# Products of zeros during the first loads, first-stage blocks in pairs, the branch ahead of the first gates, and the last convolution chunk in two halves

### What does this kernel compute?

```python
adj0 = adj - diag(adj)
edge = gru(adj0 @ x, x)                        # gates r, z, candidate n
for W, a in heads:                             # three heads
    hW = x @ W
    hp, hm = (adj0 > 0) @ hW, (adj0 < 0) @ hW
    e_plus  = leaky_relu([hp, hm] @ a)         # e_minus with hm, hp
    att = where(adj0 > 0, e_plus, -9e15); att = where(adj0 < 0, e_minus, att)
    support += softmax(att, axis=1) * adj0 @ hW / 3
node = gru(support, x)
x1 = layernorm(x + diag(adj) * (edge + node))
A = adj + I;  r = A.sum(1) ** -0.5
out = layernorm(x1 + (r[:, None] * A * r[None, :]) @ (x1 @ W.T + b))
```

### What does the change do?

Ten products of zeros are issued on TensorE before the first feature products, the head weights load from ScalarE's queue, the second chunk of features loads earlier, and the projections come four feature products later. The first-stage blocks are taken two at a time. The branch to the fast version is taken ahead of the first edge gates, and the order of gates, row sums and logarithm steps around it is new; some edge-gate steps move into the first blocks of the main loop. In every fourth block of the first chunk ScalarE clamps two heads instead of one. The last convolution chunk is summed as two halves in two banks. The final variance takes fewer steps, and the shift of the second group of rows is computed one piece later. Left out below: a semaphore's name, a wait that became unconditional, and the same moves in the general version.

```diff
@@ -29,6 +29,7 @@
...
 LEVELS = 10
+WARM_UP = 10
 STEP = 128.0
...
@@ -108,12 +109,14 @@
...
 CONV_BANKS = [3, 4, 5, 6]
-OUT_BANKS = [0, 1, 2, 7, 3]
+OUT_BANKS = [1, 2, 7, 3, 4]
+HALF = BANK // 2
 EARLY_CONV = 4
...
 GROUPS = [(0, 8), (8, 12), (12, 16)]
+SHIFT_BEHIND = [2, 4]
 VECTOR_TILES = 2
@@ -182,7 +185,7 @@
...
-    if b < NB:
+    if b < NB and b % 4 != 1:
         return HEADS - 1
...
@@ -409,12 +412,15 @@
...
             x_blocks = t["x"].rearrange("(b p) f -> p b f", p=P)
-            sp.dma_start(gatW[:, :, :], t["gat_W"].rearrange("h k f -> k h f")).then_inc(S["gat_in"], 16)
-            sp.dma_start(xT[:, 0:BANK], t["xT"][:, 0:BANK]).then_inc(xT_in[0], 16)
+            def load_features(c):
+                sp.dma_start(xT[:, c * BANK:(c + 1) * BANK], t["xT"][:, c * BANK:(c + 1) * BANK]).then_inc(xT_in[c], 16)
+
+            load_features(0)
+            load_features(1)
             for dst, src in prep_loads:
                 sp.dma_start(dst, src).then_inc(S["prep_in"], 16)
-            for c in range(1, NC):
-                sp.dma_start(xT[:, c * BANK:(c + 1) * BANK], t["xT"][:, c * BANK:(c + 1) * BANK]).then_inc(xT_in[c], 16)
+            load_features(2)
+            load_features(3)
             sp.dma_start(offdiag[:, :], t["offdiag"]).then_inc(S["offdiag_in"], 16)
...
@@ -713,25 +719,29 @@
...
+            act.dma_start(gatW[:, :, :], t["gat_W"].rearrange("h k f -> k h f")).then_inc(S["gat_in"], 16)
             for dst, src in const_loads:
                 act.dma_start(dst, src).then_inc(S["consts_in"], 16)
+            act.wait_ge(S["zeroed"], 1)
+            nc.scalar.activation(wa[:, 0:1], wa[:, 0:1], ACT.Copy)
             act.wait_ge(S["zeroed"], 3)
+
             def gat_rows(j):
...
-            for j in range(TPC):
+            for j in range(2 * TPC):
                 gat_rows(j)
...
                                  ps[:, 4, 0:6].rearrange("p (h s) -> p s h", s=2), ACT.Copy).then_inc(S["wa_ready"], 1)
-            for j in range(TPC, 2 * TPC):
+            for j in range(2 * TPC, 3 * TPC):
                 gat_rows(j)
...
             nc.scalar.activation(u_rows, ps[:, 5, :], ACT.Copy).then_inc(S["u_out"], 1)
-            for j in range(2 * TPC, NB):
+            for j in range(3 * TPC, NB):
                 gat_rows(j)
...
@@ -763,14 +773,14 @@
...
-            early_sums(0, 2)
             act.wait_ge(S["const_ready"], 3)
...
-            early_sums(2, 4)
-            act.wait_ge(S["ns_mm"], 1)
-            nc.scalar.activation(nsT[:, 0:BANK], ps[:, 0, :], ACT.Copy).then_inc(S["ns_early"], 1)
+            def first_rows_out():
+
+                act.wait_ge(S["ns_mm"], 1)
+                nc.scalar.activation(nsT[:, 0:BANK], ps[:, 0, :], ACT.Copy).then_inc(S["ns_early"], 1)
...
@@ -791,12 +801,6 @@
...
                 nc.scalar.activation(g_h[:, i % 2, :], g_r[:, i % 2, :], ACT.Tanh).then_inc(S["edge_cand"], 1)
-
-            early_sums(4, 5)
-            act.wait_ge(S["gate_ready"], 1)
-            edge_out(0)
-            edge_candidate(0)
-            early_sums(5, 8)
...
@@ -874,20 +878,29 @@
...
+                first_rows_out()
+                early_sums(0, 1)
+                act.wait_ge(S["gate_ready"], 1)
+                edge_out(0, "RHI")
+                early_sums(1, 2)
+                edge_candidate(0)
+                early_sums(2, 8)
                 sums_tile(12)
+                edge_out(0, "Z")
+                log_exp(0)
+                edge_out(1, "R")
+                log_exp(1)
+                edge_out(1, "HI")
+                lse_rows()
+                edge_out(1, "Z")
+                edge_candidate(1)
                 sums_tile(13)
-                edge_out(1, "R")
-                log_exp(0)
-                edge_out(1, "H")
-                log_exp(1)
-                edge_out(1, "IZ")
-                lse_rows()
-                edge_candidate(1)
-                edge_out(2)
+                edge_out(2, "RHI")
+                other_depths(0)
+                block_exp(0)
+                other_depths(1)
+                edge_out(2, "Z")
                 edge_candidate(2)
-                other_depths(0)
-                other_depths(1)
-                block_exp(0)
                 edge_out(3)
...
@@ -895,7 +908,7 @@
...
                         other_depths(b + LOOKAHEAD)
-                    if b == 3:
+                    if b == 5:
                         edge_candidate(3)
...
@@ -922,10 +935,9 @@
...
                 for n, (first, last) in enumerate(PIECES):
-                    c = first // TPC
-                    act.wait_ge(S["conv_out"], c + 1)
-                    nc.scalar.activation(outT[:, first * P:last * P],
-                                         ps[:, CONV_BANKS[c], first * P - c * BANK:last * P - c * BANK],
+                    act.wait_ge(S["conv_out"], n + 1)
+                    bank = CONV_BANKS[n] if n < NC else 0
+                    nc.scalar.activation(outT[:, first * P:last * P], ps[:, bank, 0:(last - first) * P],
                                          ACT.Copy).then_inc(S["outT_done"], 1)
...
@@ -1125,6 +1140,7 @@
...
+            V.memset(neg[:, 0, 0:BANK + P], 0.0).then_inc(S["warm_ready"], 1)
             V.memset(wa[:, :], 0.0).then_inc(S["zeroed"], 1)
...
@@ -1216,11 +1232,15 @@
...
-            def edge_mixed(i):
-
-                k, base, cols = i % 2, EDGE_OPS * i, slice(EDGE_CHUNKS[i] * BANK, (EDGE_CHUNKS[i] + 1) * BANK)
+            def edge_change(i):
+
+                k, cols = i % 2, slice(EDGE_CHUNKS[i] * BANK, (EDGE_CHUNKS[i] + 1) * BANK)
                 dve.wait_ge(S["edge_cand"], i + 1)
                 V.tensor_tensor(g_i[:, k, :], xT[:, cols], g_h[:, k, :], ALU.subtract).then_inc(S["edge_vec"], 1)
+
+            def edge_mixed(i):
+
+                k, base, cols = i % 2, EDGE_OPS * i, slice(EDGE_CHUNKS[i] * BANK, (EDGE_CHUNKS[i] + 1) * BANK)
                 dve.wait_ge(S["edge_read"], 4 * i + 4)
...
@@ -1228,9 +1248,6 @@
...
                                        op0=ALU.mult, op1=ALU.add).then_inc(S["edge_vec"], 1)
-
-            edge_gated(0)
-            edge_mixed(0)
...
@@ -1324,7 +1341,7 @@
...
                 dve.wait_ge(S["pow2_done"], n + 1)
-                V.scalar_tensor_tensor(out=shift[:, tiles], in0=mean2[:, tiles], scalar=-1.0, in1=rstd2[:, tiles],
+                V.scalar_tensor_tensor(out=shift[:, tiles], in0=mean2[:, tiles], scalar=-0.5, in1=rstd2[:, tiles],
                                        op0=ALU.mult, op1=ALU.mult).then_inc(S["fin_shift"], 1)
...
@@ -1341,9 +1358,15 @@
...
                                 ALU.subtract).then_inc(S["fin_moment"], 1)
+                V.scalar_tensor_tensor(out=var2[:, tiles], in0=stats2[:, tiles, 2], scalar=P * EPS, in1=stats2[:, tiles, 5],
+                                       op0=ALU.add, op1=ALU.add).then_inc(S["fin_moment"], 1)
                 dve.wait_ge(S["fin_moment"], 3 * n + 2)
-                variance(mean2[:, tiles], spread2[:, tiles], var2[:, tiles], stats2[:, tiles, 2], stats2[:, tiles, 5],
-                         "fin_moment", 3 * n + 2, "fin_step", 3 * n, "fin_var")
+                V.scalar_tensor_tensor(out=spread2[:, tiles], in0=spread2[:, tiles], scalar=0.25, in1=spread2[:, tiles],
+                                       op0=ALU.mult, op1=ALU.mult).then_inc(S["fin_step"], 1)
+                dve.wait_ge(S["fin_moment"], 3 * n + 3)
+                dve.wait_ge(S["fin_step"], n + 1)
+                V.scalar_tensor_tensor(out=var2[:, tiles], in0=var2[:, tiles], scalar=1.0 / P, in1=spread2[:, tiles],
+                                       op0=ALU.mult, op1=ALU.add).then_inc(S["fin_var"], 1)
...
@@ -1461,16 +1484,18 @@
...
+                edge_gated(0)
+                edge_change(0)
                 dve.wait_ge(S["level_split"], 1)
...
                 log_better()
+                edge_mixed(0)
                 edge_gated(1)
+                edge_change(1)
                 edge_mixed(1)
-                edge_gated(2)
-                edge_mixed(2)
                 depths(0)
...
@@ -1480,9 +1505,17 @@
...
                         norm_factors(c - 2, scale_chunk[:, :])
+                    if b == 0:
+                        edge_gated(2)
+                    if b == 1:
+                        edge_change(2)
                     if b == 2:
+                        edge_mixed(2)
+                    if b == 4:
                         edge_gated(3)
-                    if b == 4:
+                    if b == 6:
+                        edge_change(3)
+                    if b == 7:
                         edge_mixed(3)
...
@@ -1524,16 +1557,17 @@
...
                     for g, (start, end) in enumerate(GROUPS[:-1]):
-                        if end == first:
+                        if SHIFT_BEHIND[g] == n:
                             shift_piece(g, start, end)
...
                 shift_piece(len(GROUPS) - 1, *GROUPS[-1])
+                dve.wait_ge(S["fin_shift"], len(GROUPS))
```

(88 more changed lines are left out.)

### Where does the old version spend its time?

How to read it: one execution, slowest core, us unless ns; L and a number is a source line. 1 busy time by engine, 2 the same in 40 slices (tenths; PEclk the granted TensorE clock), 3 DMA queues, 4 the chain that set the end, 5 groups by cost and what they waited for, 6 DMA issues and landing times.

```text
span 401.0 us, 3615 instructions
## 1 busy us (share of the span) xinstructions
PE 373.1 (93%) x1196; PEld 164.7 (41%) x1196; DVE 251.3 (63%) x477; ACT 276.0 (69%) x333; POOL 25.5 (6%) x31
## 2 busy tenths in 40 slices
PE   3999999999799599999999899998999999999990
PEld 1543333343344244444444344443444444444440
DVE  0055443215317899997889979999694855374064
ACT  2377597428857888999999999999996660401015
POOL 1000000100000000300000500003100003001012
PEclk9999999999999799999999999999999999999996
DMA  8999999999964102334425383230203339553003
GB/s 239 379 420 364 320 324 306 379 415 404 364 260 172 41 3 101 106 105 183 186 89 200 155 314 105 102 123 20 97 0 105 106 111 412 185 235 106 0 0 105
DMA packets 25197, 76.61 MB, mean 191 GB/s; under 512 B 2977, under 2 KB 9298, under 8 KB 19026
## 3 DMA queue, kind: packets, MB, share of 16 engines
q1 hardware_dynamic: 24018, 75.87, 51.8%
q10 hardware_dynamic: 1152, 0.43, 0.4%
HBM read 75.22 MB, written 1.07 MB: 190 GB/s over the span
## 4 chain that ended last, share of the span: by engine, by line
PE 43%; ACT 24%; DVE 14%; issue 9%; DMA 7%; SPq 2%; ACTq 0%; POOLq 0%; POOL 0%; DVEq 0%
PE ps L1980 13%; PE ps L1939 11%; ACT arena L832 10%; ACT arena L825 8%; PE ps L1793 8%; DMA ring<-in_adj 6%; DVE arena L1371 5%; PE ps L1815 4%; DVE arena L1357 3%; ACT arena L738 3%; PE ps L1954 1%; PE ps L1956 1%; DMA xT<-in_xT 1%; PE ps L1800 1%; SPq L434 1%
## 5 line engine op out<-in xcount | busy, mean ns | idle before, releaser
L1939 PE MATMUL ps<-arena 128*128 128x512 f32 x384 | 172.8, 602 | 7.0 <-ACT g_z L781 4.2
L1371 DVE TENSOR_TENSOR arena<-arena,ring 128x1536 f32<-128x1536 f32 x64 | 112.5, 1759 | 8.2 <-ACT arena L832 8.2
L1939 PEld LDWEIGHTS ps<-arena 128*128 128x128 f32 x384 | 73.2, 193 | 100.6 <-issue 90.1
L832 ACT ACTIVATE arena<-arena 128x1536 f32<-128x1536 f32 x64 | 94.9, 1483 | 10.9 <-DVE arena L1357 7.5
L825 ACT ACTIVATE arena<-arena,neg_depth 128x512 f32<-128x512 f32 x112 | 74.9, 711 | 9.2 <-PE ps L1939 9.1
L1980 PE MATMUL ps<-ring,supT 128*128 128x512 f32 x128 | 57.9, 592 | 0.0
L1357 DVE TENSOR_SCALAR arena<-arena,neg_depth 128x512 f32<-128x512 f32 x80 | 37.8, 490 | 12.6 <-PE ps L1939 12.4
L1793 PE MATMUL ps<-ring,x_nat 128*128 128x512 f32 x96 | 45.1, 607 | 0.0
L742 ACT ACTIVATE arena<-ring 128x2048 fp8e4<-128x2048 f32 x16 | 30.2, 1906 | 10.8 <-DVE ring L1138 10.7
L1980 PEld LDWEIGHTS ps<-ring,supT 128*128 128x128 f32 x128 | 23.9, 190 | 27.7 <-issue 27.7
L1141 DVE TENSOR_SCALAR arena<-ring 128x2048 bf16<-128x2048 f32 x16 | 19.6, 1227 | 18.1 <-PE ps L1804 17.9
(11 more groups left out here) (158 smaller groups left out, 282.1 us busy)
## 6 DMA issues: line engine op xcount, KB each, us to landing
ring<-in_adjT SPq DMA_DIRECT2D x48, 1024.0 KB, 6.8
ring<-in_adj SPq DMA_DIRECT2D x16, 1024.0 KB, 8.7
arena<-lse_rows SPq DMA_DIRECT2D x4, 768.0 KB, 6.1
xT<-in_xT SPq DMA_DIRECT2D x4, 256.0 KB, 5.9
arena<-in_diag_row SPq DMA_DIRECT2D x4, 256.0 KB, 6.3
x_nat<-in_x SPq DMA_DIRECT2D x1, 768.0 KB, 14.0
out<-arena SPq DMA_DIRECT2D x1, 512.0 KB, 3.3
x_nat<-in_x SPq DMA_DIRECT2D x1, 256.0 KB, 8.3
```

Of the source, the lines that this page charges most:

```text
L832: nc.scalar.activation(weights[:, b % ESLOT, :, :], weights[:, b % ESLOT, :, :], ACT.Exp, scale=-1.0).then_inc(S["exp_block"], 1)
L1371: V.tensor_tensor(weights[:, e, :, :], weights[:, e, :, :], adj_block.unsqueeze(1).broadcast_to([P, HEADS, BANK]), ALU.mult).then_inc(S["w ...
L1939: last = mm(ps[:, acc_bank(c), :], gat_x[:, j, h, :], weights[:, j % ESLOT, h, :], start=j == 0 and h == 0, stop=j == NB - 1 and h == HEAD ...
```

### What were the times without the change?

| | |
|---|---|
| time, median of 3 runs (lowest to highest) | 401.84 us (397.46 to 401.89) |
| profiled execution, its time | 402.82 us |
| its span | 401.0 us |
| granted TensorE clock, mean | 0.983 |
| TensorE busy | 373.1 us (93%) |
| ScalarE busy | 276.0 us (69%) |
| VectorE busy | 251.3 us (63%) |
| moved | 76.61 MB, mean 191 GB/s |
| chain that ended last | TensorE 43%, ScalarE 24%, VectorE 14%, issue 9%, transfers 7% |

### What did the forecast say?

TensorE was taken to carry the opening, with transfers limiting its gain, and VectorE the tail. The sum was 401.8 - 4 - 3 - 1 - 2 + 0.5, about 392.5 us, range 386.5 to 398.5 us.

### Did it help?

Slower: a run takes 2.1% more time than it did.

Four executions of the changed kernel took 406.45 to 409.41 us, with a median of 408.66; the kernel before took 399.91 us (397.46 to 401.89, four executions). The ratio is 1.0213, with a 95% interval of 1.0127 to 1.0298. The ratios here leave disturbed executions out, so they can differ from the quotient of the medians.

What follows compares the result with a forecast made beforehand.

Steps and rivals of the forecast that it cites:

- The opening: Before the first blocks: zero products and paired blocks save 6.5 us on TensorE, of which 4 us survive waiting for transfers.
- The products of zeros: Ahead of the first feature products: eight passes take the later rate from the start, saving 4.4 us, counted as 3 us.
- The pairs: First-stage blocks taken two at a time: 0.5 us saved for each of seven, 3.5 us in all.
- The branch: Ahead of the main loop: VectorE's 3.66 us wait for the logarithms' first exponential shrinks through the new order, giving 3 us.
- The first blocks: Start of the main loop: less gate work ahead of them and one clamp in four handed to ScalarE give 1 us.
- The tail: End of the kernel, carried by VectorE: no power wait, fewer small operations and earlier statistics give 2 us.
- The short products of the halves: Last convolution chunk, summed in two parts: they cost a busy TensorE 0.5 us.
- The strongest way to the other side: Transfers give back nothing early; moved gates and extra short products cancel the other gains: 402 us or a little over.
- the start of the sum: The time of the kernel before, 401.8 us, from which the forecast gains were subtracted.

### Why was the prediction wrong?

It forecast 392.5 us, and the kernel took 408.66: slower by 2.1% (1.3 to 3.0%). The main cause is the new order of ScalarE's work around the branch. With two moves in that order undone, four row sums ahead of the branch again and one candidate with four gates behind the second block's exponential, the kernel took 398.16 us, 10.5 us less, and no longer differed from the kernel before (ratio 0.998 to 1.0085). The first move alone gave 5.0 us, the second alone 3.2 us. A weighing, below, is VectorE's product of a block with `adj`.

- **The opening, 4 us: right as far as the bounds of the scores.** They were there at 86.30 us instead of 90.97 (86.15 to 89.12 in the five experiments). The products of zeros gave eight feature passes in 3.02 us from the start. The pairs gave 0.3 us each, not 0.5. That the gain would survive to the end failed in the next step, and no run shows it in the time.
- **The branch, forecast to give 3 us: the step that failed.** The prediction counted the two row sums directly ahead of the logarithms' first exponential, and that one would now be behind it. It did not follow the eight row sums ahead of those, which the diff moves behind the branch. They free the slots that the transfers fill. ScalarE now stood 4.79 us at the branch ahead of all eight, where it had stood 4.61 us with them done, and made its first sum at 94.0 instead of 87.8; from 88 to 100 us the transfers fell from 406 to 178 GB/s; the last tile that ScalarE had to sum ahead of the exponential came late, and the exponential at 119.61, 0.8 us earlier than before where 3 us on top of the opening's gain were forecast. TensorE waited 6.21 us for these logarithms, and the gates behind them, which the first block needs, ran from 122.0 to 127.2 us at a granted clock of 0.50, the level of 1.2 GHz, so that the first weighing was only 0.25 us early. With four sums ahead of the branch the transfers moved 404 GB/s from 88 to 100 us, the exponential came at 115.85, and the time fell by 5.0 us.
- **The first blocks, forecast to give 1 us: the wrong sign.** VectorE's gate steps of the third chunk went behind the first weighing, but ScalarE's candidate that needs them, and four gates behind it, stayed ahead of the second exponential. The second weighing was 4.42 us later than before, and the last still 5.12 us later. With candidate and gates behind that exponential, the second weighing came at 136.92 instead of 141.52 us and the time fell by 3.2 us. The clamps handed to ScalarE were not tried by themselves. Counting the work that leaves the stretch ahead of the blocks was not enough; the question was who waits in order behind it.
- **A term that was missing: the branch stands free.** TensorE used to have the first edge gates to do while the flag was made, and stood 1.22 us. Now it stood 3.52 us, and 6.5 us with the four row sums ahead of the branch again; the next two passes took 1.9 to 2.1 us instead of 1.02, at a granted clock of 0.50 in the longer case. With three gates ahead of the branch the wait was 2.55 us, but the time did not move (398.22 us, on another chip, beside 398.16), so what it costs in time is open.
- **The tail, 2 us less 0.5 for the halves: right.** The last weighing was 5.12 us late and the last shift 400.56 - 397.15 = 3.41 us late: 1.7 us won in the trace. The short products of the halves, forecast at 0.5 us, cost less: the first copy of the convolution's output was 5.16 us late and the last 5.39, where the weighing ahead of them was 5.12.
- **The strongest way to the other side** named the transfers and the gates moved into the first blocks, but as work that costs time, and at 402 us. What happened were waits in ScalarE's order.

Of the 16.2 us between forecast and time, the two moves give back 10.5. Another 1.9 us lie in the start of the sum: it began at 401.8 us, from three executions, and the four beside the changed kernel have 399.91. The 3.8 us left are gains that did not come; the runs do not show of which term.

Two things stay open. The traces show 3.6 us of the loss, from 401.0 to 404.6; the other executions of the changed kernel ran at 0.963 to 0.972 of the clock, against 0.983 in the traced one, and took 1.7 to 3.0 us more. TensorE's waits fit that, as the stretches of 88 to 100 and 115 to 125 us, in which it waited, show 0.86 and 0.80, but those executions were not traced. And opening and tail alone, with the middle of before, took 399.00 us (ratio 0.9945 to 1.0036): no gain in time is shown for them, where 5.5 us were forecast. The trace shows 2.3 us won at the last weighing and more in the tail, but it is compared with an execution of the kernel before that was slower than the median, so the traces look better than the times.

### What carries over to other kernels?

When an operation moves on an engine that works in order, look at everything that it passes, and at what each of these frees: a slot, a bank, a buffer that a transfer waits for. When half of a pair of steps is moved later on one engine, find the place of the other half on the engine that answers it. And where a branch waits for a flag, look at what each engine has queued ahead of it: three gates there cut TensorE's wait from 6.53 to 2.55 us here, though a gain in time was not shown.

### What did the runs show of the hardware?

- TensorE's wait at the branch was longer when transfers were full: it stood 3.52 and 3.60 us in two kernels that moved 108 and 97 GB/s during that wait, and 6.32 and 6.53 us in two that moved 406 and 404. That full transfers are the cause was not tried by itself, and ScalarE's wait does not follow them: it stood 4.79 and 4.46 us in the first two, 4.12 and 4.14 in the other two, and 4.06 to 5.17 us in all seven kernels. The Trainium skill's page "Runtime: NRT & Kernel Launch", section "Instruction fetch mechanics", says that a taken branch out of the pages at hand has to wait for a transfer that brings the target. The trace agrees in kind, with six packets of the instruction queues from 88 to 97 us in the changed kernel, and gives these lengths.
- In the first 19 us of the kernel before, the clock column reads 1.00, the level of 2.4 GHz, and yet eight passes took 5.19 us there and 3.02 us later. With ten products of zeros ahead it was 3.02 us at once; the loads were also put in another order, and the two were not tried apart. So the column does not show this slower start; the durations of passes do.
- After a wait TensorE came back at the lower level of its clock: behind 6.53 us of waiting at the branch the granted clock was 0.50, the level of 1.2 GHz, from 96.4 to 100 us, and two passes took 2.08 us; behind 1.22 us in the kernel before it stayed 1.00.
- The same opening put the bounds of the scores at 86.15 to 89.12 us in six traces. What spreads it by 3 us was not found; it is as much as the gains that the last runs looked for.
